# A prologue rearranged: warming matmuls, fold order, stack transfers on two queues

## The chip, the cores and the metric

The kernel runs on one core of one Trainium2 chip. The metric is the device time of one execution in microseconds, as the median of several runs. A profile comes from one further execution, whose own time and span are given.

## The reference

x is 8 sequences of 512 rows of 128 numbers (fp32). Four blocks follow each other, each as x = x + block(layernorm(x)):

```python
x = x + attn_a(layernorm(x))   # 16 heads of 8; k, v through a latent of 32; scores times decay
x = x + ffn(layernorm(x))      # sigmoid(xr W_r) * (relu(xk W_k)^2 W_v), xr, xk mix x with the row before
x = x + attn_b(layernorm(x))   # rotary, one shared key/value head, causal
x = x + ffn(layernorm(x))
# attn_a, without the clips:
k, v = x @ Wk, x @ Wv
latent = (k + v) @ W_down_kv
k_rec, v_rec = latent @ W_up_k, latent @ W_up_v
scores = (q @ k_rec.T) * scale * exp(-1e-4 * abs(i - j))
out = softmax(scores) @ v_rec @ Wo
```

## The kernel before

Everything stays on the chip. There are 16 jobs, one for each sequence and attention (8 of kind A, then 8 of kind B). Job n holds the scores, exponentials and products of its own attention and, between them, the auxiliary steps that finish job n-1 and prepare job n+1. Its work is cut into units (16 in kind A: 4 quads of heads by 4 tiles of keys). A unit is two pairs of heads. For each pair TensorE writes scores into one of three PSUM slots (L851, L854), VectorE multiplies the diagonal blocks by a table (L962), and ScalarE takes the exponential of 128x1024 numbers (L734). Two units later TensorE multiplies the result with v into `o_bank` (`products`, L892). The order of all of it is written out by hand, one instruction stream per engine, with semaphores between them.

The decay is folded into queries and keys. Each is multiplied by a growing and a falling table (`fold_up`, `fold_down`), which gives four variants: QM, QP, KP, KM. QM and KP serve the blocks on and right of the diagonal, QP and KM those left of it; unit 0 needs only QM and KP, unit 1 all four. Scores are formed from 16-bit parts for precision: each variant is rounded (`parts[v][:, 0]`), the rest is taken (`rest_part`, L580), and four transfers of 128 KB for each variant spread the two parts over the rows of a stack (`stack_terms`, L505): two of part 0 and two of part 1. Unit 0 waits for the eight transfers of QM and KP, unit 1 for the eight of QP and KM.

The prologue does job 0's share of this without cover. SP loads `pack_first` (identity and weights), `w_up`, the fold tables, the second x and the rest; ScalarE's queue loads the first x. TensorE folds the weights through (k + v) and the latent in four small steps (L902 to L908), each copied by ScalarE (L739). VectorE and POOL form the layer norm (POOL the root); TensorE transposes it (pre_xt, L797), ScalarE copies it (L713). Two warming matmuls (`keep_warm`, L898, into slot 2 and read by nobody), the q projection (L804), the key projection into `o_bank` (L914) and that of v (L917) follow, and then 20 warming matmuls. A matmul of fp32 shows as two instructions in the rows. VectorE folds QM, QP (L1280, L1281), KP, KM (L1283, L1284), ScalarE rounds QM, KP and KM (L742 to L746), POOL rounds QP. SP issues the transfers of QM, QP and KM, ScalarE's queue those of KP. `place_v` (L1037) puts v into its heads; slot 2 holds the projected v until then, so the third pair of scores waits for it.

The auxiliary steps all go through one PSUM bank, `aux_bank`, in a fixed order (`aux_steps`): in job 0 pre_xt after unit 2, q after 3, k after 4, norms after 7, v after 9. The semaphores `aux_filled` and `aux_emptied` count them.

Of the kernel before, what the change touches and what calls it, by code (L numbers as in the profile page):

```python
# [9 lines left out]
ALU = mybir.AluOpType  # L10
ACT = mybir.ActivationFunctionType
AX = mybir.AxisListType

P = 128
# [18 lines left out]
QM, QP, KP, KM = range(4)  # L33
# [100 lines left out]
def build(nc, dram, out):  # L134
    with ExitStack() as ctx:
        def sb(name, shape, dt=F32):
            return ctx.enter_context(nc.sbuf_tensor(name, shape, dt))

        def sem(name):
            return ctx.enter_context(nc.semaphore(name))  # L140

        X = sb("residual", [P, B, TILES, P])
        packs, w = {}, {}
# [14 lines left out]
        w_v_half = sb("w_v_half", [P, P])  # L158
        mu_rest = sb("mu_rest", [P, 2])
        minus_half = sb("minus_half", [P, TILES])  # L160

        ln_names = "mean_sum mean_dif m2_sum mean dif_sq var_p var_eps rstd".split()
        ln = {side: {n: sb(f"{side}_{n}", [P, TILES]) for n in ln_names} for side in ("pre", "post")}
# [36 lines left out]
        loaded = {pack: sem("loaded_" + pack) for pack in PACKS}  # L200
        up_loaded, x_first, x_second, x_rest = sem("up_loaded"), sem("x_first"), sem("x_second"), sem("x_rest")
        tables_loaded = sem("tables_loaded")
        pool_consts, dve_consts, mu_ready = sem("pool_consts"), sem("dve_consts"), sem("mu_ready")
        w_summed = sem("w_summed")

# [38 lines left out]
        def copied(n, name):  # L244
            return AUX_AT[n, name] + 1
# [254 lines left out]
        def stack_terms(eng, v, n, part):  # L500

            eng.wait_ge(parts_done[v] if part else rounded[v], n + 1)
            for term in range(TERMS):
                if PARTS_OF[v][term] == part:
                    eng.dma_start(stacks[v][n % 2][term:P:TERMS, :, :], parts[v][:, part, :])\  # L505
                       .then_inc(stacked[v][n % 2], 16)
# [15 lines left out]
        @block.sync  # L522
        def _(sp):
            xs = dram["x"].rearrange("b (t p) d -> p b t d", p=P)
            sp.dma_start(packs["first"][:], dram["pack_first"]).then_inc(loaded["first"], 16)
            sp.dma_start(w_up[:], dram["w_up"]).then_inc(up_loaded, 16)
            sp.dma_start(packs["fold"][:], dram["pack_fold"]).then_inc(loaded["fold"], 16)
            sp.dma_start(X[:, 1:2, :, :], xs[:, 1:2]).then_inc(x_second, 16)
            sp.dma_start(packs["rest"][:], dram["pack_rest"]).then_inc(loaded["rest"], 16)
            sp.dma_start(norm_sum[:], dram["norm_sum"]).then_inc(tables_loaded, 16)  # L530
            sp.dma_start(mask[:], dram["mask"]).then_inc(tables_loaded, 16)

            def stack(n):

                if n > 1:
                    sp.wait_ge(scores_done, 2 * unit_base(n - 1))
                if kind_of(n) == "A":
                    for v in (QM, QP, KP, KM):
                        if n or v != KP:
                            stack_terms(sp, v, n, 0)  # L540
                            stack_terms(sp, v, n, 1)
                    return
                sp.wait_ge(parts_done[KP], n + 1)
                sp.dma_start(stacks[KP][n % 2][64:P, 0, :], stacks[KP][n % 2][0:64, 0, :])\
                  .then_inc(stacked[KP][n % 2], 16)
                stack_terms(sp, QM, n, 0)
                stack_terms(sp, QM, n, 1)

            stack(0)
            sp.dma_start(X[:, 2:B, :, :], xs[:, 2:B]).then_inc(x_rest, 16)  # L550
            for n in range(JOBS):
                if n + 1 < JOBS:
                    stack(n + 1)
                else:
                    sp.wait_ge(aux_emptied, copied(JOBS - 1, "norms"))
                    sp.dma_start(norm_rows[0:1, 0, :], norms[0:32, :]).then_inc(norms_moved, 16)
                    sp.dma_start(norm_rows[0:1, 1, :], norms[32:64, :]).then_inc(norms_moved, 16)
                if n > B:
                    sp.wait_ge(x_done, n)
                    sp.dma_start(out[n - 1 - B].rearrange("(t p) d -> p t d", p=P), X[:, n - 1 - B, :, :])\  # L560
                      .then_inc(stored, 16)

            for half in range(2):
                tiles = slice(2 * half, 2 * half + 2)
                sp.wait_ge(last_done, half + 1)
                sp.dma_start(out[B - 1].rearrange("(t p) d -> p t d", p=P)[:, tiles], X[:, B - 1, tiles, :])\
                  .then_inc(stored, 16)
            sp.wait_ge(stored, 16 * (B + 1))
            general(sp, general_sync)

        def round_part(eng, v, n, ready):

            if n:
                eng.wait_ge(stacked[v][(n - 1) % 2], stacked_target(v, n - 1))
            eng.wait_ge(*ready)
            eng.tensor_copy(parts[v][:, 0, :], folded[v][:]).then_inc(rounded[v], 1)  # L576

        def rest_part(eng, v, n):
            eng.wait_ge(rounded[v], n + 1)
            eng.tensor_tensor(parts[v][:, 1, :], folded[v][:], parts[v][:, 0, :], ALU.subtract)\  # L580
               .then_inc(parts_done[v], 1)
# [120 lines left out]
        def _(act):  # L702
# [39 lines left out]
            act.activation(parts[QM][:, 0, :], folded[QM][:], ACT.Copy).then_inc(rounded[QM], 1)  # L742
            act.wait_ge(first_folded, 2)
            act.activation(parts[KP][:, 0, :], folded[KP][:], ACT.Copy).then_inc(rounded[KP], 1)
            act.wait_ge(first_k_taken, 1)
            act.activation(parts[KM][:, 0, :], folded[KM][:], ACT.Copy).then_inc(rounded[KM], 1)  # L746
            stack_terms(act, KP, 0, 0)
            stack_terms(act, KP, 0, 1)
            for n in range(JOBS):
                for u in range(UNITS[kind_of(n)]):  # L750
                    exponentials(n, u, 0)
                    exponentials(n, u, 1)
                    for at, name, halves in aux_steps(n):
                        if at == u and 1 in halves:
                            step(n, name)
                    if kind_of(n) == "B" and u == 8:
                        scale_previous_r(n)
# [5 lines left out]
        def _(pe):  # L763
# [129 lines left out]
                                         start=first, stop=final and kt == 3)  # L893
                last.then_inc(products_done, 1)

            def keep_warm(count):
                for _ in range(count):
                    pe.matmul(slots[2][:, 0:P], ident, ident, start=True, stop=True)  # L898

            pe.wait_ge(loaded["first"], 16)  # L900
            pe.wait_ge(w_summed, 1)
            pe.transpose(first_banks[0][:, 0:P], w_sum[:], ident).then_inc(w_made, 1)  # L902
            pe.wait_ge(w_taken, 1)
            pe.matmul(first_banks[1][0:LAT, 0:P], w["w_down"], w_sum_t[:], start=True, stop=True).then_inc(w_made, 1)
            pe.wait_ge(w_taken, 2)
            pe.wait_ge(up_loaded, 16)
            for i, up in ((2, UP_K), (3, UP_V)):
                pe.matmul(first_banks[i][:, 0:P], w_lat_t[:], w_up[:, up, :], start=True, stop=True).then_inc(w_made, 1)  # L908
            step(-1, "pre_xt")
            keep_warm(2)  # L910
            step(-1, "q")
            xs = ln["pre"]["xt"]
            pe.wait_ge(w_taken, 3)
# [3 lines left out]
                last = pe.matmul(first_banks[5][:, t * P:(t + 1) * P], xs[:, 1 + t * P:1 + (t + 1) * P], w_vv[:],  # L917
                                 start=True, stop=True)
            last.then_inc(first_v, 1)
            keep_warm(20)  # L920
            for n in range(JOBS):
                for u in range(UNITS[kind_of(n)]):
                    g = unit_base(n) + u
                    scores(n, u, 0)
                    scores(n, u, 1)
                    if g >= LAG:
                        products(g - LAG)
                    for at, name, halves in aux_steps(n):
                        if at == u:
                            step(n, name, halves)  # L930
# [17 lines left out]
        def _(dve):  # L948
# [291 lines left out]
            def bound(step):  # L1240
# [24 lines left out]
                if step == 3:  # L1265
# [2 lines left out]
                    dve.wait_ge(bound_step, 8)  # L1268
                    dve.tensor_copy(flag[:], flag_f[:]).then_inc(flag_done, 1)

            dve.memset(ln["post"]["xt"][:, 0:1], 0.0).then_inc(dve_consts, 1)
            dve.wait_ge(loaded["first"], 16)
            dve.tensor_tensor(w_sum[:], w["wk_a"], w["wv_a"], ALU.add).then_inc(w_summed, 1)
# [4 lines left out]
            dve.wait_ge(loaded["fold"], 16)  # L1278
            filled(-1, "q")
            dve.tensor_tensor(folded[QM][:], aux[:], w["fold_down"], ALU.mult).then_inc(first_folded, 1)  # L1280
            dve.tensor_tensor(folded[QP][:], aux[:], w["fold_up"], ALU.mult).then_inc(aux_emptied, 1)  # L1281
            dve.wait_ge(first_k, 1)
            dve.tensor_tensor(folded[KP][:], o_bank[:], w["fold_up"], ALU.mult).then_inc(first_folded, 1)  # L1283
            dve.tensor_tensor(folded[KM][:], o_bank[:], w["fold_down"], ALU.mult).then_inc(first_k_taken, 1)  # L1284
            rest_part(dve, KP, 0)
            dve.wait_ge(pool_consts, 11)
            dve.wait_ge(dve_consts, 1)
            place_v(-1)
            rest_part(dve, KM, 0)
            dve.wait_ge(x_second, 16)  # L1290
            ln_sums("pre", 1)
            ln_variance("pre", 2)
# [4 lines left out]
            n = JOBS  # L1297
# [112 lines left out]
```

## Time and profile before

| what | value |
|---|---|
| median of 3 runs | 563.74 us (563.23 to 563.87) |
| the profiled execution's own time | 564.2 us |
| its span | 562.3 us |
| mean granted clock of TensorE | 0.99 |
| TensorE busy | 514.0 us, 91% |
| ScalarE busy | 425.0 us, 76% |
| VectorE busy | 388.2 us, 69% |
| POOL busy | 339.1 us, 60% |

PE is TensorE, PEld its weight load, DVE is VectorE, ACT is ScalarE, POOL is GpSimd; SPq and ACTq are DMA issues on SP and on ScalarE. Times are microseconds from the span's start. Rows of a timeline give start, duration, engine, line, operation, names out<-in, shapes, count, and in brackets the idle time before it with what ended it; several instructions of a kind are merged into one row. The granted clock is a share of 2.4 GHz; 0.5 is 1.2 GHz.

### The profile page before, as it was taken

To read this page: it belongs to the slowest core of one execution; us is meant where nothing else is said; L and a number is where in the kernel's file an instruction comes from. 1 tells how busy PE (TensorE), PEld (TensorE's weight loads), DVE (VectorE), ACT (ScalarE), POOL (GpSimd) and SP (SyncE) were. 2 spreads that over 40 slices of the span, in tenths; PEclk is the share of its full clock that TensorE was granted. 3 is DMA by queue.
4 is the path that set the end of the run, shared out by engine and by line. 5 is a ranking of instruction groups with operands and counts; after the bars stand their busy time and mean duration, and the time that the engine had idled before them with its cause. 6 is when DMAs were issued, how large, how long until landed. Compare 5 with 4: busy or idle time off the path is not lost.

```text
span 562.3 us, 11727 instructions
## 1 busy us (share of the span) xinstructions
PE 514.0 (91%) x4599; PEld 205.5 (37%) x4599; DVE 388.2 (69%) x1021; ACT 425.0 (76%) x490; POOL 339.1 (60%) x357
## 2 busy tenths in 40 slices
PE   5699999999999999999998999999999999999873
PEld 3422323323233232332333343534444444444352
DVE  2547777777777777778777767676776758485763
ACT  2479888888988988888887777778686868687710
POOL 4654574776647766477473767768686767373311
PEclk9889999999999999999999999999999999999998
DMA  6732130220202203022001010101010100101000
GB/s 234 231 116 67 43 105 6 76 76 28 97 28 76 76 22 105 27 76 76 2 1 43 1 44 1 43 20 44 20 43 20 34 29 21 42 7 57 2 19 22
DMA packets 30681, 29.25 MB, mean 52 GB/s; under 512 B 3200, under 2 KB 29472, under 8 KB 30496
## 3 DMA queue, kind: packets, MB, share of 16 engines
q1 hardware_dynamic: 29520, 27.69, 15.0%
q8 instruction: 38, 0.62, 0.5%
q10 hardware_dynamic: 1104, 0.79, 0.4%
q14 instruction: 19, 0.16, 0.1%
HBM read 4.86 MB, written 2.10 MB: 12 GB/s over the span
## 4 chain that ended last, share of the span: by engine, by line
PE 61%; DVE 17%; ACT 14%; POOL 3%; issue 2%; SPq 1%; DMA 1%; DVEq 0%
PE o_bank L892 23%; ACT probs L734 13%; PE aux_bank L804 6%; PE scores L860 5%; DVE scores L962 5%; PE aux_bank L826 3%; PE aux_bank L818 3%; PE aux_bank L823 3%; PE scores L851 3%; PE aux_bank L808 3%; PE scores L854 3%; PE scores L867 2%; DVE mix_k L1080 2%; PE aux_bank L800 2%; POOL part_k L519 2%
## 5 line engine op out<-in xcount | busy, mean ns | idle before, releaser
L734 ACT ACTIVATE probs<-scores 128x1024 f32<-128x1024 f32 (+1 forms) x448 | 404.7, 968 | 102.0 <-DVE scores L962 94.9
L892 PE MATMUL o_bank<-probs,v_heads 128*32 128x512 f32 x1024 | 138.1, 611 | 2.5 <-DVE o_blocks L1045 1.8
L962 DVE TENSOR_TENSOR scores<-scores,pack_fold 128x256 f32<-128x256 f32 x256 | 104.1, 423 | 46.1 <-PE scores L854 43.0
L892 PE MATMUL o_bank<-probs,v_shared 128*32 128x512 f32 (+3 forms) x1024 | 88.6, 441 | 0.0
L854 PE MATMUL scores<-stack 32*128 32x256 f16 (+3 forms) x512 | 60.5, 298 | 6.4 <-ACT probs L734 5.7
L962 DVE TENSOR_TENSOR scores<-scores,pack_rest 128x256 f32<-128x256 f32 x128 | 50.0, 422 | 10.4 <-PE scores L860 9.3
L851 PE MATMUL scores<-stack 32*128 32x256 f16 (+2 forms) x384 | 43.2, 280 | 10.4 <-ACT probs L734 6.9
L617 POOL TENSOR_TENSOR residual<-gated,residual 128x512 f32<-128x512 f32 x15 | 19.1, 1276 | 54.5 <-DVE gated L1089 54.5
L580 POOL TENSOR_TENSOR parts<-folded,parts 128x512 f16<-128x512 f32 x38 | 44.5, 1172 | 9.7 <-ACT parts L742 6.7
L860 PE MATMUL scores<-stack 32*128 32x384 f16 (+2 forms) x384 | 47.4, 331 | 2.7 <-ACT probs L734 2.7
L512 POOL TENSOR_SCALAR pre_normed<-residual,pre_moments,pre_rstd 128x128 f32<-128x128 f32 x60 | 47.6, 804 | 2.6 <-POOL pre_rstd L598 2.5
L512 POOL TENSOR_SCALAR post_normed<-residual,post_moments,post_rstd 128x128 f32<-128x128 f32 x60 | 46.9, 794 | 1.6
L851 PEld LDWEIGHTS scores<-stack 32*128 32x128 f16 x384 | 14.8, 91 | 74.2 <-ACT probs L734 54.6
L598 POOL TENSOR_TENSOR post_rstd<-post_var_eps,minus_half 128x4 f32<-128x4 f32 x16 | 16.5, 1028 | 37.1 <-DVE post_var_eps L979 37.1
L598 POOL TENSOR_TENSOR pre_rstd<-pre_var_eps,minus_half 128x4 f32<-128x4 f32 x16 | 16.5, 1031 | 32.5 <-DVE pre_var_eps L979 32.5
L1089 DVE SCALAR_TENSOR_TENSOR gated<-gate,aux_bank 128x512 f32<-128x512 f32 x15 | 10.3, 688 | 34.7 <-PE aux_bank L826 34.7
L576 POOL CAST parts<-folded 128x512 f16<-128x512 f32 x37 | 22.6, 611 | 19.3 <-DVE folded L993 18.2
L860 PEld LDWEIGHTS scores<-stack 32*128 32x128 f16 x384 | 14.6, 90 | 49.0 <-ACT probs L734 25.1
L892 PEld LDWEIGHTS o_bank<-probs,v_heads 128*32 128x32 f32 x1024 | 20.6, 108 | 31.0 <-issue 27.6
L854 PEld LDWEIGHTS scores<-stack 32*128 32x128 f16 x512 | 19.9, 93 | 32.0 <-ACT probs L734 30.5
L892 PEld LDWEIGHTS o_bank<-probs,v_shared 128*32 128x32 f32 x1024 | 23.5, 108 | 21.7 <-issue 12.6
L612 POOL TENSOR_TENSOR act_k<-relu_k 128x512 f32<-128x512 f32 x15 | 15.6, 1040 | 26.0 <-DVE relu_k L1085 26.0
(123 smaller groups left out, 781.1 us busy)
## 6 DMA issues: line engine op xcount, KB each, us to landing
stack<-parts SPq DMA_DIRECT2D x156, 128.0 KB, 2.1
out_dram<-residual SPq DMA_DIRECT2D x7, 256.0 KB, 2.3
pack_rest<-pack_rest_dram SPq DMA_DIRECT2D x1, 1742.0 KB, 9.0
pack_fold<-pack_fold_dram SPq DMA_DIRECT2D x1, 576.0 KB, 4.7
stack<-parts ACTq DMA_DIRECT2D x4, 128.0 KB, 2.4
stack<-stack SPq DMA_DIRECT2D x8, 64.0 KB, 1.9
pack_first<-pack_first_dram SPq DMA_DIRECT2D x1, 272.0 KB, 3.3
residual<-x_dram ACTq DMA_DIRECT2D x1, 256.0 KB, 4.1
```

What stands on the lines that cost most here:

```text
L512: last = eng.tensor_scalar(t_["normed"][:, t, :], X[:, b, t, :], t_["moments"][:, t, 0:1], t_["rstd"][:, t:t + 1], ALU.subtract, ALU.mult)
L576: eng.tensor_copy(parts[v][:, 0, :], folded[v][:]).then_inc(rounded[v], 1)
L580: eng.tensor_tensor(parts[v][:, 1, :], folded[v][:], parts[v][:, 0, :], ALU.subtract)\
L598: pool.tensor_tensor(ln[side]["rstd"][:], ln[side]["var_eps"][:], minus_half[:], ALU.pow)\
L617: pool.tensor_tensor(xb(b), gated[:], xb(b), ALU.add).then_inc(x_done, 1)
L734: act.activation(dst, src, ACT.Exp, scale=scale / (LIFT * LIFT)).then_inc(exp_done, 1)
L804: last = pe.matmul(aux[:, cols], weight, ln["pre"]["xt"][:, pre_cols], start=True, stop=True)
L851: pe.matmul(slot[:, i * S:i * S + edge], stacks[KM][buf][rows, quad, keys], stacks[QP][buf][rows, quad, 0:edge], start=True, stop=True)
L854: last = pe.matmul(slot[:, i * S + edge:(i + 1) * S], stacks[KP][buf][rows, quad, keys], stacks[QM][buf][rows, quad, edge:S], start=True, ...
L860: last = pe.matmul(slot[:, i * S:i * S + S - kt * P], stacks[KP][buf][rows, 0, kt * P:(kt + 1) * P], stacks[QM][buf][rows, quad, kt * P:S] ...
L892: last = pe.matmul(o_bank[32 * j:32 * j + 32, q0:S], v, probs[:, g % 4, j, col:col + S - q0], start=first, stop=final and kt == 3)
L962: dve.tensor_tensor(blocks, blocks, table_ap(table, 2), op).then_inc(diag_done, 1)
```

## The change

A 128x128 tile `idle_tile` is set to zero by VectorE as its first instruction, and `keep_warm` multiplies this tile by itself instead of the identity, into a bank of choice. TensorE issues seven warming matmuls before anything is loaded, two after each of the first two steps of folding the weights, six before pre_xt, three instead of two before q, 19 instead of 20 before the first scores, and eight more, into `aux_bank`, between the scores of unit 0 and what follows. VectorE folds KP ahead of QP, rounds KM itself (ScalarE did) and places v behind the parts of KM. The two transfers of KM's part 0 go from SP to ScalarE's queue, which then issues six.

```diff
+        idle_tile = sb("idle_tile", [P, P])
+        idle_ready = sem("idle_ready")
...
                     for v in (QM, QP, KP, KM):
+
+                        if n or v not in (KP, KM):
+                            stack_terms(sp, v, n, 0)
                         if n or v != KP:
-                            stack_terms(sp, v, n, 0)
                             stack_terms(sp, v, n, 1)
...
             act.activation(parts[KP][:, 0, :], folded[KP][:], ACT.Copy).then_inc(rounded[KP], 1)
-            act.wait_ge(first_k_taken, 1)
-            act.activation(parts[KM][:, 0, :], folded[KM][:], ACT.Copy).then_inc(rounded[KM], 1)
             stack_terms(act, KP, 0, 0)
             stack_terms(act, KP, 0, 1)
+            stack_terms(act, KM, 0, 0)
...
-            def keep_warm(count):
+            def keep_warm(count, bank=slots[2]):
                 for _ in range(count):
-                    pe.matmul(slots[2][:, 0:P], ident, ident, start=True, stop=True)
-
+                    pe.matmul(bank[:, 0:P], idle_tile[:], idle_tile[:], start=True, stop=True)
+
+            pe.wait_ge(idle_ready, 1)
+            keep_warm(7)
             pe.wait_ge(loaded["first"], 16)
             pe.wait_ge(w_summed, 1)
             pe.transpose(first_banks[0][:, 0:P], w_sum[:], ident).then_inc(w_made, 1)
+            keep_warm(2)
             pe.wait_ge(w_taken, 1)
             pe.matmul(first_banks[1][0:LAT, 0:P], w["w_down"], w_sum_t[:], start=True, stop=True).then_inc(w_made, 1)
+            keep_warm(2)
             pe.wait_ge(w_taken, 2)
             pe.wait_ge(up_loaded, 16)
             for i, up in ((2, UP_K), (3, UP_V)):
                 pe.matmul(first_banks[i][:, 0:P], w_lat_t[:], w_up[:, up, :], start=True, stop=True).then_inc(w_made, 1)
+            keep_warm(6)
             step(-1, "pre_xt")
-            keep_warm(2)
+            keep_warm(3)
             step(-1, "q")
...
-            keep_warm(20)
+            keep_warm(19)
             for n in range(JOBS):
                 for u in range(UNITS[kind_of(n)]):
                     g = unit_base(n) + u
                     scores(n, u, 0)
                     scores(n, u, 1)
+                    if g == 0:
+
+                        pe.wait_ge(aux_emptied, copied(-1, "q"))
+                        keep_warm(8, aux)
...
+            dve.memset(idle_tile[:], 0.0).then_inc(idle_ready, 1)
             dve.memset(ln["post"]["xt"][:, 0:1], 0.0).then_inc(dve_consts, 1)
...
             dve.tensor_tensor(folded[QM][:], aux[:], w["fold_down"], ALU.mult).then_inc(first_folded, 1)
-            dve.tensor_tensor(folded[QP][:], aux[:], w["fold_up"], ALU.mult).then_inc(aux_emptied, 1)
             dve.wait_ge(first_k, 1)
             dve.tensor_tensor(folded[KP][:], o_bank[:], w["fold_up"], ALU.mult).then_inc(first_folded, 1)
+            dve.tensor_tensor(folded[QP][:], aux[:], w["fold_up"], ALU.mult).then_inc(aux_emptied, 1)
             dve.tensor_tensor(folded[KM][:], o_bank[:], w["fold_down"], ALU.mult).then_inc(first_k_taken, 1)
             rest_part(dve, KP, 0)
+            round_part(dve, KM, 0, (first_k_taken, 1))
+            rest_part(dve, KM, 0)
             dve.wait_ge(pool_consts, 11)
             dve.wait_ge(dve_consts, 1)
             place_v(-1)
-            rest_part(dve, KM, 0)
```

## Rows read from the trace of the kernel before

**Rows 1.** The page: span, TensorE's busy share, its granted clock in 40 slices.

```profile
span 562.3 us, 11727 instructions
...
PE 514.0 (91%) x4599; PEld 205.5 (37%) x4599; DVE 388.2 (69%) x1021; ACT 425.0 (76%) x490; POOL 339.1 (60%) x357
...
PEclk9889999999999999999999999999999999999998
```

**Rows 2.** The chain that ended last, 0 to 60 us: start, duration, what.

```profile
0.73 4.09 DMA residual<-x_dram
...
21.29 2.07 DMA stack<-parts
```

**Rows 3.** The timeline, 0 to 20 us.

```profile
0.80 0.06 DVE L1271 MEMSET post_xt<- 128x1 f32 x1 [0.80 <-PEq L1403]
...
4.47 0.44 PE L902 MATMUL scores<-pack_first,w_sum 128*128 128x128 f32 x1 [4.47 <-DVE w_sum L1273]
...
5.28 0.63 PE L904 MATMUL scores<-w_sum_t,pack_first 128*32 128x128 f32 x2 [0.37 <-ACT w_sum_t L739]
...
6.27 1.22 PE L908 MATMUL scores<-w_up,w_lat_t 32*128 32x128 f32 x4 [0.36 <-ACT w_lat_t L739]
...
8.67 1.12 PE L797 MATMUL aux_bank<-pack_first,pre_normed 128*128 128x128 f32 x4 [1.18 <-DVE pre_normed L512]
...
10.57 2.05 PE L804 MATMUL aux_bank<-pre_xt,pack_first 128*128 128x512 f32 x2
...
12.41 1.92 PE L914 MATMUL o_bank<-pre_xt,w_kk 128*128 128x512 f32 x2
...
14.11 7.78 SPq L505 DMA_DIRECT2D stack<-parts  x12
...
14.36 0.69 DVE L1283 TENSOR_TENSOR folded<-o_bank,pack_fold 128x512 f32<-128x512 f32 x1 [0.34 <-PE o_bank L914]
...
15.27 4.63 PE L898 MATMUL scores<-pack_first 128*128 128x128 f32 x40
...
15.75 2.60 ACTq L505 DMA_DIRECT2D stack<-parts  x4
```

**Rows 4.** The timeline, 20 to 60 us: TensorE, and one step of POOL.

```profile
20.47 0.40 PE L854 MATMUL scores<-stack 32*128 32x512 f16 x4 [0.57 <-DMA stack<-parts]
20.67 3.13 POOL L512 TENSOR_SCALAR pre_normed<-residual,pre_moments,pre_rstd 128x128 f32<-128x128 f32 x4
...
23.50 0.24 PE L851 MATMUL scores<-stack 32*128 32x128 f16 x4 [2.63 <-DMA stack<-parts]
...
32.90 1.06 PE L892 MATMUL o_bank<-probs,v_heads 128*32 128x512 f32 x8
...
34.45 1.12 PE L804 MATMUL aux_bank<-pre_xt,w_kk 128*128 128x512 f32 x2 [0.49 <-DVE folded L993]
...
58.49 0.66 PE L797 MATMUL aux_bank<-pack_first,pre_normed 128*128 128x128 f32 x4
```

**Rows 5.** The timeline of ScalarE, 20 to 60 us.

```profile
24.40 3.77 ACT L734 ACTIVATE probs<-scores 128x1024 f32<-128x1024 f32 x4 [1.10 <-DVE scores L962]
29.03 0.60 ACT L713 ACTIVATE pre_xt<-aux_bank 128x512 f32<-128x512 f32 x1 [0.86 <-PE aux_bank L797]
30.04 1.94 ACT L734 ACTIVATE probs<-scores 128x1024 f32<-128x1024 f32 x2 [0.41 <-DVE scores L962]
33.84 1.95 ACT L734 ACTIVATE probs<-scores 128x1024 f32<-128x1024 f32 x2 [1.86 <-DVE scores L962]
36.78 9.28 ACT L734 ACTIVATE probs<-scores 128x1024 f32<-128x1024 f32 x10 [0.99 <-DVE scores L962]
```

**Rows 6.** Windows: busy time of each engine, granted clock, DMA share, GB/s.

```profile
24.50:25.00 0.50, 0.00 (x0) 0.00 (x0) 0.50 (x2) 0.50 (x1) 0.50 (x2) 0.91 0.93 246
...
25.00:31.70 6.70, 6.22 (x33) 1.75 (x34) 1.23 (x4) 5.43 (x7) 0.80 (x1) 0.50 0.72 210
...
17.00:20.50 3.50, 2.93 (x30) 2.77 (x29) 2.33 (x11) 0.00 (x0) 1.40 (x2) 1.00 1.03 339
```

## The prediction, written before the change was run

> **What bounds the kernel now.** I read the page first [rows 1]: TensorE is busy 91% of a 562.3 us span, and its granted clock is lowest in slices 2 and 3. An average says nothing of an edit that touches only the first 25 us, so I went on to the chain that ended last, over the first 60 us [rows 2]. It is one unbroken path: the load of the first x (4.09 us), the layer norm, the q projection, the stack transfers issued one by one on the SP queue, and the landing of the last of them at 23.36. Then I read the timeline of the prologue [rows 3], those of TensorE and of ScalarE up to 60 us [rows 4, 5], and clock and DMA rate by stretch [rows 6].
>
> The reader is to see three things.
> First, TensorE works at its lower level in the prologue although no drop is recorded there: the q projection takes 2.05 us, the same shape 1.12 us at 34.45 [rows 3, 4]. The transposes take 1.12 against 0.66 us. From 15.27 on a warming matmul (two instructions) costs 4.63/20 = 0.23 us, twice that at the lower level [rows 3].
> Second, SP issues 12 stack transfers in 7.78 us, one each 0.65, from 14.11 on. Unit 0 starts at 20.47, when those of QM and KP have landed; unit 1 needs the last KM and starts at 23.50 [rows 3, 4].
> Third, in the nearly idle stretch before unit 1 the granted clock falls to 0.5 shortly before 25 and stays there until 31.7, with 6.22 of 6.70 us busy [rows 6]. Products of a unit, 1.06 us at the upper level [rows 4], then cost twice that, and ScalarE, which has 0.93 us of exponentials after 0.93 us when nothing disturbs it (9.28 for ten), stands idle 0.86 before its copy of pre_xt, then 0.41, 1.86 and 0.99 us. Only from 36.78 does it run through [rows 5].
>
> **The change, part by part.** I work it out as new start times.
>
> *Warming from the first microsecond.* The zero tile is ready soon after DVE's first instruction at 0.80 [rows 3], so TensorE starts at about 1.1. Seven warming matmuls at the lower level are 7 x 0.46 = 3.2 us, to about 4.4, where pack_first and w_sum arrive anyway: no cost. When does the clock rise? Before, the first fast instructions came after unbroken work from 10.57 to about 14.7, 4.1 us; the second rise came after 6.2 us of work at the lower level [rows 6]. From 1.1 that gives 5.2 to 7.3; I take 6.3. The Trainium skill (TensorE: Matmul & The Clock Gate, "What's actually happening") says the window in which the gate looks at TensorE runs freely and doesn't start with the kernel, so by it either end of that span can come in a run of the same kernel. The two rows, 2 us apart, agree.
>
> *Is pre_xt delayed?* Ahead of it TensorE now has 2+2+6 = 10 more warming matmuls. Wholly at the lower level that is 4.6 us, plus its own 0.44 + 0.63 + 1.22 = 2.3 for the folded weights [rows 3], 6.9 us from 4.47, until 11.4. What lies behind the rise is halved: the end is 4.47 + 3.45 + (rise - 4.47)/2, so 8.3 for a rise at 5.2, 8.8 at 6.3, 9.3 at 7.3. pre_xt started at 8.67, so it is late by 0 to 0.7, in the middle 0.2 to 0.3.
>
> *The path to the keys.* Transposes 0.66 instead of 1.12 save 0.46; q at 1.12 instead of 2.05 saves 0.93. The three warming matmuls (0.7) fit under ScalarE's copy of 0.60 [rows 5] and its waits. Against the delay the q projection ends 0.7 to 1.4 earlier; I take **1.1** (12.66 to 11.55). The key projection then ends at about 12.7 instead of 14.33, since its own 1.9 are halved too: **1.6**.
>
> *Folds and roundings on VectorE.* Folding KP ahead of QP costs KP nothing: it no longer waits for QP's fold, which filled the wait for the key projection before. QP's fold ends about 14.1, as late as before; but POOL rounds it behind rest QM, which is 1.1 early and goes to 14.2, so QP's parts are not held up. Rest KP now has three folds ahead of it: it ends at 12.7 + 1.9 + 0.7 = 15.3, when ScalarE has issued KP's first two transfers. KM's rounding goes from ScalarE to VectorE. The trace has no such copy there; I bound it by half and by twice a fold's 0.69 [rows 3] and take 0.7. KM's parts are then there at about 17.0 and SP reaches them at 18.2: hidden, by 1.2, at either bound. place_v moves behind them, to end near 17.8, and slot 2 is wanted at 21: hidden by 3. The sums of the second layer norm, behind it, start about as before.
>
> *Stack transfers.* SP issues 10 instead of 12 ahead of the end: 2 x 0.65 = **1.3**. Its first is 1.1 early, so the last is issued at 18.9 instead of 21.29 and lands, with 2.07 [rows 2], at 21.0 instead of 23.36: 2.4. ScalarE issues six instead of four, its last ending near 18.0; the first exponential is behind them but isn't due before 19.6: hidden. Unit 0 starts when KP's last has landed: it was issued at 17.7 (the last quarter of ScalarE's 2.60 from 15.75 [rows 3]) and unit 0 came 2.7 behind it, so now 17.7 - 1.65 + 2.7 = 18.75 instead of 20.47. Are the DMA engines full? With both queues issuing their share is 1.03 at 339 GB/s, from 17.0 to 20.5 [rows 6]. The Trainium skill (DMA: Bandwidth & Descriptors, "Issuing engines are not separate DMA queues") says that the issuing engines share the same 16 DMA engines; by it alone the move of two transfers to the other queue would give nothing in that stretch, and unit 1 would be 1.3 later than I sum. By the rows, 16 transfers of 128 KB at 0.39 us each are 6.2 us of engines, from about 14.5, so until 20.9: just within the 21.0 of the queue. If they don't overlap so well, add up to 1.3.
>
> *Warming between units 0 and 1.* Scores of unit 0 end at 19.15; 8 x 0.23 = 1.85 puts unit 1 at 21.05, when its stacks land: no cost at the full clock, up to 0.3 if the stacks were sooner. Unit 1 starts at 21.1 instead of 23.50, its first exponential at 22.0 instead of 24.40: **2.4**.
>
> *What the clock gives back.* TensorE is never idle for more than about 1 us from 1.1 on, so I let it stay at its upper level. With the durations at that level I lay out units 1 to 5: exponentials 2 to 5 run from 22.0 to 25.75. pre_xt's transposes follow the products of unit 0 at 24.3 (POOL's normed rows, a 3.13 us step [rows 4] that starts as now or 0.3 earlier, are there by 23.8), so the copy runs to 26.35 with no stall. q ends at 27.65; VectorE folds QM ahead of unit 4's diagonal, exponential 8 starts at 28.85 (stall 0.65). k waits for QP's fold and ends at 30.6; exponential 10 starts at about 31.75 (stall 1.0) and nothing stalls behind. It started at 36.78: 5.0 earlier, so 2.6 beyond the 2.4. Of 4.1 us of stalls 1.6 stay.
>
> From there both kernels have ScalarE running through [rows 5], and everything later waits for other engines only, so the shift stays. Sum: 1.1 + 1.3 + 2.6 = **5.0 us**. Profiled execution: 562.3 - 5.0 = 557.3 of span; its 564.2 become 559.2. The median of the runs lies 0.5 lower (563.74), so **558.7**.
>
> **Rivals.**
> *The clock falls again.* TensorE still has gaps near 18.5 and 22.5, and the 2.6 us of the last term hang on the clock. Before, it did nothing for 2.63 us and then little until 25 [rows 4]; now its gaps are about 1 at most. From 34 to 60 it works with gaps of 0.5 and more at the upper level. Then 563.7 - 2.4 = 561.3. Chance 0.12.
> *The DMA engines or the split queues hold unit 1.* The share near 1 speaks for it; against it, that it lasts only while both queues issue: behind it the last four of SP go out one each 0.65. Then unit 1 is at 22.4: 560.0. Chance 0.13.
> *Warming holds the work up (the slower side).* If matmuls on zeros left the clock at its lower level, pre_xt would start at 11.4, with the three more 3.0 us late, and the eight after unit 0 cost 3.7, so unit 1 starts near 27.5, 4.0 later: 567.8. It decides from a rise later than about 10. The 40 instructions on the identity, mostly zeros, ran fast, but the rise came before them. Chance 0.04.
> *The gain is given back*: a later wait in job 0 (POOL's normed rows, SP's transfers for job 1) that doesn't move. I found none that lies within 0.9 us of the path before 36.8. Then about 563.5. Chance 0.06.
>
> **How the numbers follow.** The forecast has 0.65: its own range, from the rise (0.4 either way), the stalls (0.6) and the rounding, is 557.7 to 559.7. With the two rivals on the fast side 557.3 to 561.5 leaves out less than 2 in 10. 0.2% is 1.1 us, about what can be told from no change. Faster than that: 0.65 + 0.12 + 0.13 = 0.90; same 0.06; slower 0.04.
>
> **What would show it.** q at about 10.4 taking near 1.1 us; ten SP issues before x's rest, the last stack at about 18.9; unit 0 at 18.8 and unit 1 at 21.1; no fall of the clock before the end; exponential 10 at about 31.8. The prediction is wrong if the clock is low anywhere between 20 and 35, if pre_xt starts behind 9.4, or if the same exponential is 5 us early and the end isn't.

## The result, and the profile after

| | before | changed |
|---|---|---|
| median of 14 executions each | 563.92 us | 561.93 us |
| lowest to highest | 562.75 to 564.95 | 559.99 to 563.54 |
| profiled execution, its span | 564.2, 562.3 us | 559.99, 558.0 us |

The ratio is 0.9963 (95% interval 0.9952 to 0.9974): 2.0 us faster. The forecast was 5.0 us faster, 558.7 us, with a range from 557.3 to 561.5; the measured 561.93 lies above it. The profiled execution alone is 4.3 us of span shorter. It is the shortest of the fourteen, so this profile by itself shows a kernel that most executions are not. Each execution's mean granted clock was recorded too: the six at 0.993 or more have a mean of 560.8 us, the eight below it 562.6.

The page of the changed kernel; it answers to [rows 1]:

```profile
span 558.0 us, 11828 instructions
...
PE 516.9 (93%) x4649; PEld 210.2 (38%) x4649; DVE 390.0 (70%) x1023; ACT 424.3 (76%) x489; POOL 339.8 (61%) x357
...
PEclk9999999999999999999998999999999999999998
```

Here the clock doesn't fall in slices 2 and 3, but slice 22 has an 8 where the kernel before has a 9. The timeline of the changed kernel, 0 to 24 us, which answers to [rows 3, 4]:

```profile
1.04 3.36 PE L901 MATMUL scores<-idle_tile 128*128 128x128 f32 x14 [1.04 <-DVE idle_tile L1283]
...
8.59 0.66 PE L800 MATMUL aux_bank<-pack_first,pre_normed 128*128 128x128 f32 x4
...
10.03 1.10 PE L807 MATMUL aux_bank<-pre_xt,pack_first 128*128 128x512 f32 x2
...
12.62 7.50 SPq L507 DMA_DIRECT2D stack<-parts  x10
12.71 4.41 PE L901 MATMUL scores<-idle_tile 128*128 128x128 f32 x38
13.40 5.05 ACTq L507 DMA_DIRECT2D stack<-parts  x6
14.86 1.37 DVE L580 CAST parts<-folded 128x512 f16<-128x512 f32 x1
19.63 0.40 PE L857 MATMUL scores<-stack 32*128 32x512 f16 x4 [2.51 <-DMA stack<-parts]
19.95 2.05 PE L901 MATMUL aux_bank<-idle_tile 128*128 128x128 f32 x16
21.98 0.24 PE L854 MATMUL scores<-stack 32*128 32x128 f16 x4
```

The q projection is fast and ends 1.5 us earlier. Ten issues on SP take 7.50 us, not 6.5. Warming ahead of unit 0 ends at 17.1 and TensorE then waits 2.51 us for KP's transfers. Unit 1 starts at 21.98, 1.5 us earlier than before; its last transfer had landed at 21.84, and the eight warming matmuls end at 22.0. ScalarE's timeline of the same kernel, against [rows 5]:

```profile
22.88 3.77 ACT L738 ACTIVATE probs<-scores 128x1024 f32<-128x1024 f32 x4 [0.42 <-DVE scores L974]
26.51 0.63 ACT L717 ACTIVATE pre_xt<-aux_bank 128x512 f32<-128x512 f32 x1
26.99 1.98 ACT L738 ACTIVATE probs<-scores 128x1024 f32<-128x1024 f32 x2
29.59 1.95 ACT L738 ACTIVATE probs<-scores 128x1024 f32<-128x1024 f32 x2 [0.61 <-DVE scores L974]
32.52 9.28 ACT L738 ACTIVATE probs<-scores 128x1024 f32<-128x1024 f32 x10 [0.98 <-DVE scores L974]
```

Exponentials are counted from 0, as in the prediction: unit 1's first is number 2, and the rows of ten begin with number 10. From number 2 to number 10 it takes 9.64 us, before 12.38: 2.74 given back by the clock. The two stalls that stay are 0.61 and 0.98 us (0.65 and 1.0 forecast). So exponential 10 starts 1.52 + 2.74 = 4.26 us earlier, nearly the difference of the two spans, 4.33.

That these two numbers are so close is luck. Two things behind exponential 10 cancel. First, the clock of the changed kernel falls once more, from 295.2 to 298.6 us, which the kernel before doesn't show. TensorE had just waited 1.24 us for VectorE; below that row is the window of the fall:

```profile
294.87 1.74 PE L823 MATMUL aux_bank<-mix_k,pack_rest 128*128 128x512 f32 x2 [1.24 <-DVE mix_k L1092]
...
295.20:298.60 3.40, 3.40 (x18) 0.34 (x16) 2.68 (x6) 2.78 (x4) 0.00 (x0) 0.50 0.18 59
```

From exponential 10 to the wo step in the tail (TensorE's product of the output weights, at 538.75 here and 541.92 before) it takes 506.23 us, before 505.14: 1.09 lost. Second, what follows VectorE's last instruction, the last write to DRAM and the end of the program, takes 4.2 us here and 5.3 before: 1.15 gained.

```profile
553.80 0.43 DVE L1332 TENSOR_TENSOR residual<-gated,residual 128x256 f32<-128x256 f32 x1
...
556.97 0.42 DVE L1318 TENSOR_TENSOR residual<-gated,residual 128x256 f32<-128x256 f32 x1
```

The first row is of the changed kernel (span 558.0), the second of the kernel before (562.3).

### The profile page after: what moved, and what is told of

Read it like the earlier page. It is cut to its first block, busy times and chain, and to the rows that moved or that the text cites. A ratio compares the mean times of both kernels' runs of the same rounds, so it can differ in the third digit from the quotient of the medians.

```text
span 558.0 us, 11828 instructions
## 1 busy us (share of the span) xinstructions
PE 516.9 (93%) x4649; PEld 210.2 (38%) x4649; DVE 390.0 (70%) x1023; ACT 424.3 (76%) x489; POOL 339.8 (61%) x357
## 3 DMA queue, kind: packets, MB, share of 16 engines
q1 hardware_dynamic: 29232, 27.42, 15.1%
## 4 chain that ended last, share of the span: by engine, by line
PE 63%; DVE 17%; ACT 14%; POOL 3%; issue 2%; DMA 1%; ACTq 0%; DVEq 0%
PE o_bank L895 23%; ACT probs L738 13%; PE aux_bank L807 6%; PE scores L863 5%; DVE scores L974 5%; PE aux_bank L829 3%; PE aux_bank L821 3%; PE aux_bank L826 3%; PE aux_bank L811 3%; PE scores L854 3%; PE scores L857 3%; PE scores L870 2%; PE aux_bank L823 2%; DVE mix_k L1092 2%; PE aux_bank L803 2%
## 5 line engine op out<-in xcount | busy, mean ns | idle before, releaser
L602 POOL TENSOR_TENSOR post_rstd<-post_var_eps,minus_half 128x4 f32<-128x4 f32 x16 | 16.5, 1031 | 37.1 <-DVE post_var_eps L991 37.1
L602 POOL TENSOR_TENSOR pre_rstd<-pre_var_eps,minus_half 128x4 f32<-128x4 f32 x16 | 16.5, 1033 | 33.5 <-DVE pre_var_eps L991 33.5
```

Source lines behind the costliest of these rows:

```text
L602: pool.tensor_tensor(ln[side]["rstd"][:], ln[side]["var_eps"][:], minus_half[:], ALU.pow)\
```

## The experiments

Theory A: the clock falls or doesn't by the luck of the moment, because TensorE still idles in the prologue. Theory B: what the long executions lose lies elsewhere, in the middle or in the tail. "Fill" below means 30 instead of 19 warming matmuls ahead of unit 0. Each batch had its own executions of the kernel before beside it (medians 563.3 to 564.0), so ratios are compared.

**The same kernel again.** No edit.

> The changed kernel, unaltered. Its profiled execution has a span of 558.0 us and a mean clock of 0.994, but the 14 executions spread over 559.99 to 563.54 us (spans 558.0 to 561.4), and those with a long span have a mean clock of 0.987 to 0.991. Theory A (the clock in the prologue is a matter of luck): in some executions the clock falls within the first 35 us, because TensorE still has idle stretches there (17.1 to 19.6 us above all), and 0.005 less of mean clock is about 5.6 us more at the lower level. Then the spread comes back here, and the profile, if it falls on a long execution, shows 0.5 somewhere between 17 and 35 us. Theory B: the loss lies elsewhere (a fall in the middle of the kernel or in its tail) and has nothing to do with the prologue; then a profile of a long execution has its first exponentials as early as the short one.

Measured: 561.19 us, ratio 0.9959 (0.9937 to 0.9980), 559.54 to 566.44. This profile fell on a longer execution, span 560.8. Its windows (busy time of each engine, then granted clock, DMA share, GB/s):

```profile
17.90:19.80 1.90, 0.00 (x0) 0.00 (x0) 1.68 (x10) 0.00 (x0) 0.01 (x1) 1.00 1.04 340
20.50:21.00 0.50, 0.50 (x6) 0.50 (x6) 0.50 (x2) 0.21 (x1) 0.40 (x2) 0.84 0.96 326
21.00:24.00 3.00, 3.00 (x22) 2.56 (x23) 0.08 (x1) 1.72 (x2) 3.00 (x4) 0.50 0.67 152
24.00:24.50 0.50, 0.40 (x7) 0.00 (x0) 0.46 (x2) 0.00 (x0) 0.50 (x2) 0.75 0.99 377
...
548.00:553.00 5.00, 4.69 (x16) 3.69 (x17) 2.30 (x4) 0.00 (x0) 0.51 (x1) 0.50 0.00 0
```

and its timeline around unit 1:

```profile
9.34 0.60 PE L800 MATMUL aux_bank<-pack_first,pre_normed 128*128 128x128 f32 x4
...
20.22 3.25 PE L901 MATMUL aux_bank<-idle_tile 128*128 128x128 f32 x16
23.40 0.30 PE L854 MATMUL scores<-stack 32*128 32x128 f16 x4
...
34.15 9.29 ACT L738 ACTIVATE probs<-scores 128x1024 f32<-128x1024 f32 x10 [0.98 <-DVE scores L974]
```

TensorE did nothing up to 19.89; at about 20.8, while it is busy again, the clock falls to 0.5, until about 24.2. The eight warming matmuls, meant to hold it up, now run at the lower level, take 3.25 instead of 2.05 us and hold up unit 1 to 23.40; exponential 10 starts 1.6 us later than in the other profile. The rise came later too: pre_xt at 9.34 instead of 8.59. And there is a second fall, behind 546 us, in the tail, which the change doesn't touch: the stretch from the wo step (539.43) to the start of the last matmuls takes 14.87 us here, 12.61 in both profiles above. The span is 2.8 us longer: 1.6 from the prologue (theory A), 2.3 from the tail (theory B), less 0.95 that the fall at 295 us had cost the other one. So both theories hold. There are three places where the clock falls in some executions; the middle one, which stands in 2 of the 17 profiles (after and f_restlate, about 1 us lost in each), was not filled in any run.

**Fill alone**, and the two halves of the change alone:

```diff
-            keep_warm(19)
+            keep_warm(30)
```

> 30 instead of 19 warming matmuls ahead of the first scores: 11 x 0.23 = 2.5 us more, which fills the idle stretch of 17.1 to 19.6 us and should not delay unit 0. Theory A: the executions draw together near the short ones, spans 558.0 to 559.0, mean clock 0.993 to 0.995, about 1.5 to 2 us below the changed kernel's median. Theory B: spread and median stay as those of the changed kernel, 561.9 within 0.5 us.

Measured: 559.39 us, 0.9937 (0.9916 to 0.9957). Five executions at 558.93 to 559.45, three at 561.5 to 563.2. Its profile has no fall in the prologue, and one behind 545 us.

> The kernel before with the fold order, VectorE's rounding of KM and the six transfers on ScalarE's queue, without any of the new warming. By the prediction: two issues less on SP, unit 1 1.3 us earlier, 562.6 us. A rival: the transfers share the DMA engines (the landings of KP's transfers became slower in the changed kernel, 3.2 us instead of 2.4), unit 1 gains less than 0.7 us and the time stays within 0.5 us of before. In either case the clock falls near 22 to 25 us as before.

Measured: 562.19 us, 0.9978 (0.9963 to 0.9993). Unit 1 at 22.14, so 1.36 us earlier; the clock falls at about 22.4 for 6.8 us. The prediction's side of the two, and 1.4 us less than the kernel before beside it.

> The kernel before with all of the new warming (zero tile, 7 + 2 + 2 + 6 + 3 + 19 + 8) and the old fold order and queues. By the prediction's sum 1.1 + 2.6 = 3.7 us faster, 560.2, if the clock stays up; by theory A a spread of 559.5 to 563.5 and a median near 562.3; unit 1 at about 22.3 us in a short execution.

Measured: 562.90 us, 0.9984 (0.9968 to 0.9999), 560.51 to 564.49. Unit 1 at 22.71; in the profile the clock falls at 24.8 and again behind 547 us. The median is 0.6 us above theory A's 562.3 and the range lies 1 us higher than its own; the sum's 560.2 is missed by 2.7 us.

**The tail filled too**, in four kernels:

```diff
-                keep_warm((6, 12, 4, 4, 0)[k])
+                keep_warm((10, 20, 10, 4, 2)[k])
```

> The kernel before, with more warming in its tail only (10, 20, 10, 4, 2 matmuls ahead of the five last steps instead of 6, 12, 4, 4, 0). Theory: there are two places where the clock can fall by luck of its moment, the prologue and the tail behind 540 us (there it fell for 6.8 us in three of six profiles and cost 2.2 us each time). With the tail filled, no fall before the last matmul; the executions draw together: median about 562.7, none above 564. Rival: the tail's fall is not made by its gaps, spread and median stay at 563.6.

Measured: 562.9 us, 0.9991 (0.9978 to 1.0004), 562.08 to 564.38. The range narrows a little, one execution is above the 564 expected as the highest, and the median is not told from before. The mean clocks say more: of the 100 executions of the kernel before in these batches, 29 have 0.983 or 0.984, at 564.0 to 566.1 us; of before_tail's eleven none is below 0.990. That fits a tail without a fall.

> The changed kernel with the same tail. What it has against before_tail is then the prologue alone. If the clock falls between 20 and 24 us in a share of the executions, they form two groups about 1.6 us apart (559.7 and 561.3); the ratio to before_tail is 0.9945 to 0.9965. Rival: the prologue isn't a matter of luck, one group only, at about 559.7.

Measured: 561.49 us, 0.9978 (0.9957 to 0.9998). Not two groups but a spread from 559.95 to 565.13, and two executions near 565 still have a clock of 0.984, though the tail is filled; where it fell in them is not known. Against before_tail's median that is 0.9975, less than expected. In its profile the clock falls at 21.1 us and rises at 27.9; the stretch between, in the windows:

```profile
21.50:27.00 5.50, 4.34 (x29) 1.44 (x28) 1.52 (x4) 4.29 (x5) 3.83 (x5) 0.50 0.97 257
```

Falls thus last 3.4 us in one execution and 6.8 in another, so their cost isn't one number. Nor is it for one length: from exponential 2 to 10 it takes 9.64 us where the clock stays up, and with 6.8 us at the lower level 11.06 here, 11.12 in before_tail, 11.87 in order_only and 12.38 in the kernel before.

> Both idle stretches filled: 30 warming matmuls ahead of unit 0 and the tail. By the theory neither fall is left: one group, all executions within 1 us, median 558.9 to 559.5. The predicted 558.7 was made for a kernel whose clock never falls. Rival: still 1.5 us of spread from the rise at 4.5 to 8 us.

Measured: 559.30 us, 0.9932 (0.9919 to 0.9945), five executions from 559.29 to 559.78. The windows of its profile show the clock at its upper level, where it stays from 6.3 to 555.9 us, and TensorE all but without a gap ahead of unit 0 (0.16 us):

```profile
12.80:19.80 7.00, 7.00 (x63) 6.80 (x61) 6.28 (x16) 0.64 (x2) 3.67 (x4) 1.00 0.68 223
20.00:40.00 20.00, 17.43 (x154) 5.88 (x158) 10.79 (x28) 17.16 (x19) 14.44 (x17) 1.00 0.56 173
540.00:554.00 14.00, 11.11 (x87) 9.84 (x85) 7.63 (x22) 1.20 (x2) 2.89 (x2) 1.00 0.03 9
```

In this profile the clock doesn't fall before the last matmul has run, and the median is 2.2 us below after_tail's beside it. Its repetition:

> The same kernel as fill30_tail, whose five timed executions lay at 559.29 to 559.78 with a clock of 0.999 in the profile. If its clock never falls before the end: 559.3 within 0.3 and no execution above 560.5. If those five were luck: a second group near 561 as in the changed kernel.

Measured: 559.87 us, 0.9939 (0.9921 to 0.9957); five executions at 559.16 to 560.12, one at 562.04, where none above 560.5 was expected. Two have a clock of 0.993 instead of 0.998 or more, those at 560.12 and 562.04. The falls are rarer, not gone.

> As the one before, without the eight warming matmuls between units 0 and 1. They end at about 22.4 us, unit 1's stacks land at about 21.7: without them unit 1 starts up to 0.7 us earlier when the clock stays up. Against it, TensorE is then idle from 20.5 to 21.7 and in the gaps of unit 1: if the clock needs the cover it falls in a share of the executions, the median rises by 1 us or more and the spread comes back. By the first reading 558.5, by the second 560.

Measured: 562.49 us, 0.9984 (0.9972 to 0.9996). Without the eight matmuls between units 0 and 1 this kernel is 2.6 to 3.2 us slower, which is more than the second reading said (560). Its timeline and windows:

```profile
20.16 0.40 PE L857 MATMUL scores<-stack 32*128 32x512 f16 x4 [0.43 <-DMA stack<-parts]
22.22 0.24 PE L854 MATMUL scores<-stack 32*128 32x128 f16 x4 [1.66 <-DMA stack<-parts]
```

```profile
22.50:23.00 0.50, 0.12 (x4) 0.00 (x0) 0.35 (x2) 0.49 (x1) 0.50 (x2) 0.98 0.96 168
23.00:29.50 6.50, 5.91 (x36) 1.52 (x36) 2.04 (x6) 5.11 (x6) 2.51 (x3) 0.50 0.80 227
```

Without them unit 1 starts at 22.22, with them at 22.29: they delay nothing while the clock is up. Here the clock fell at 23.0, behind an idle stretch of 1.66 us and within one of 0.42.

**Order, queues and early warming, from the filled kernel.** KM's first two transfers back to SP:

```diff
-                        if n or v not in (KP, KM):
+                        if n or v != KP:
                             stack_terms(sp, v, n, 0)
...
-            stack_terms(act, KM, 0, 0)
```

> The base with KM's first two transfers back on SP (12 + 4), the fold order and VectorE's rounding kept. If SP's issues bound unit 1: 1.3 us later. If the DMA engines do: unit 1 within 0.4 us, and unit 0 starts earlier, because KP's transfers no longer share with KM's; 559.3 to 559.8.

Measured: 561.42 us, 0.9952 (0.9933 to 0.9971). Unit 1 at 23.25, 1.0 us later than in the filled kernel (1.2 later than in its repetition), with 0.99 us of waiting for a transfer; and the clock falls at 24.7. So with twelve issues on SP they bound unit 1, and the time contains the cost of a fall as well.

> Base of this batch: the changed kernel with both idle stretches filled, 559.3 us, clock up throughout, unit 1 at 22.3 us. Here the old fold order, ScalarE's rounding of KM and 12 + 4 transfers come back, so the difference is what the order and the queues are worth with a clock that doesn't fall. The prediction's step says 1.3 us (two issues): 560.6. Rival: the first SP issues stall anyway (a 1.4 to 1.6 us long issue at 14.6 us in every kernel that starts its transfers early), and the end is set by the DMA engines: 559.7 to 560.0.

Measured: 561.2 us, 0.9956 (0.9939 to 0.9974), 559.95 to 564.13. Unit 1 at 22.73: order, rounding and queues together are worth 0.44 us of its start against fill30_tail (22.29) and 0.72 against its repetition (22.01). Unit 1 is 0.52 earlier than in f_sp12, but that is no price of the fold order: one long issue on SP took 1.68 us there and 1.30 here, and the same kernel's two profiles already have 1.64 and 1.21. What order and rounding cost is not shown. Nor is all of the spread the clock's: seven executions with one mean clock, 0.998, lie between 559.95 and 561.33. One other part is the end of the program, which took 4.0 to 4.3 us behind VectorE's last instruction in 14 of the 17 profiles and 5.1 to 5.3 in three (before, warm_only, f_delay).

> f_oldorder with 11 instead of 8 warming matmuls between units 0 and 1, which fills the 0.64 us that TensorE waits for the last transfers. f_oldorder's profile shows a fall at 24.2 us and its executions spread over 4 us (561.2). If the idle time ahead of unit 1 decides over the clock, they draw together at 559.7 to 560.0 and the difference to 559.3 is the worth of the fold order and the queues: 0.4 to 0.7 us, not the 1.3 of the prediction. If not (the gap of 1.36 us behind unit 1 decides), the spread stays.

Measured: 561.42 us, 0.9965 (0.9952 to 0.9977). The profile has no fall in the prologue and a span of 557.6, yet the executions spread over 3.4 us. Filling the wait ahead of unit 1 isn't enough; TensorE's next wait, 1.36 us behind unit 1, stays and is 1.0 in the new order. That this second gap decides was not tried alone.

> The base without the warming of the first 10 us (no 7 + 2 + 2 + 6, two instead of three ahead of q, 26 ahead of unit 0). The q projection then takes 2.05 us again and the first transfer leaves 1.2 us later. The prediction's step gives that 1.1 us: 560.4. Rival: the long issue near 14.6 us vanishes when the transfers start later (it is absent from the three profiles that start them at 13.8 or later), so most of the 1.2 us is not there to lose: 559.5 to 559.8.

Measured: 560.39 us, 0.9944 (0.9925 to 0.9963). The q projection takes 2.05 us and exponential 10 starts at 33.79 instead of 32.83. The time is the first expectation's, but by luck. The last stack transfer lands at 22.37, in the filled kernel at 22.16, and KP's last at 20.13, there at 19.82: the transfers lose 0.2 to 0.3 us and not 1.1, as the rival said. The rest comes from my filler, which ended at 21.0 and held unit 0 until 20.94, 0.8 us behind KP's landing.

> The base with the bulk load (pack_rest, 1742 KB, and the two small tables) issued behind job 0's transfers instead of ahead of them, 27 warming matmuls ahead of unit 0. If the long issue near 14.6 us comes from that load's traces in the queues, it vanishes; the last SP issue leaves at 18.7 instead of 19.8 and unit 1 starts at 21.3 or earlier, as first predicted: 558.3 to 558.6. If it has another cause, SP's fourth issue still takes 1.5 us and the time stays at 559.3, or is longer where the later load delays the tables.

Measured: 559.93 us, 0.9927 (0.9903 to 0.9951). SP's fourth issue still takes 1.73 us: the bulk load isn't the cause. Its profile has the fall in the middle, at 295.7 us.

> The filled kernel with the transfers held back by about 1.1 us (11 instead of 6 warming matmuls ahead of pre_xt, 25 instead of 30 ahead of unit 0), nothing else changed. If the long issue belongs to the moment (ends near 16.3 us whatever the transfers do), it vanishes or shrinks below 0.3 us, the last SP issue leaves at 19.8 to 20.0 as in the undelayed kernel, and the time stays within 0.3 us of 559.3: the early start was worth nothing. If it belongs to the transfers, it moves along, and the time rises by the delay, to 560.4.

Measured: 561.21 us, 0.9952 (0.9935 to 0.9969). The last SP issue starts at 20.17, as against 19.79 and 19.26 in the undelayed kernel's two profiles, and unit 1 at 22.38 against 22.29 and 22.01. The transfers began only 0.5 to 0.7 us later. A long issue (1.39 us) is there again, now SP's second, and ends at 15.5, earlier than in the undelayed kernel (16.5 and 15.9). The time says nothing here, because unit 1 now had 0.87 us of idle time ahead of it and the clock fell at 25.4.

The long issue did move, and the trace shows with what. The program is itself loaded piece by piece while it runs, by queues that the profile calls "instruction" (q8 and q14, 39 and 18 packets in the changed kernel). There one such load of 16 KB (0.02 MB in the row) lies among the stack transfers, from 14.44 to 15.79 us; from 14 to 17 us:

```profile
q8 instruction: 1, 0.02, 2.8%
```

The long issue begins just behind its start, at 14.62, and ends at 16.21. All 13 profiles with a long issue have such a load, which starts at 13.9 to 15.1, and the long issue ends 0.3 to 0.4 us behind its end; in f_delay the load comes first of all, at 13.85. The four without (before, before_tail, order_only, f_noearly) have no such load between 0 and 27 us. The kernels with early warming run more instructions ahead of the transfers, so the load probably comes earlier by that. No run moved the load alone, so that it makes the issue long is likely and not shown.

## Why the prediction was wrong

*Warming and pre_xt.* Right: late by 0 in one profile and 0.7 in another, the bounds given. The rise itself came at 5.0 and 7.2 us there, and at 4.0 in after_tail, a little ahead of the 5.2 to 7.3 forecast. The Trainium skill (TensorE: Matmul & The Clock Gate, "What's actually happening") says that the gate looks in a window that runs freely of the kernel; two executions of one kernel with pre_xt at 8.59 and 9.34, and falls at 20.8, or not at all before the end of the prologue, agree.

*q and the keys.* q ends 1.5 us earlier instead of 1.1, the keys 2.35 instead of 1.6: better than summed.

*Stack transfers: this step failed in its size.* I had the last SP issue at 18.9 and unit 1 at 21.1; they were at 19.5 and 21.98, although SP began 0.4 earlier than I had it. One issue took 1.59 us, of 0.60 otherwise:

```profile
14.62 1.59 SPq L507 DMA_DIRECT2D stack<-parts  x1
14.97 1.25 ACTq L507 DMA_DIRECT2D stack<-parts  x1
```

All kernels with early warming show such an issue on SP, ending between 15.5 and 16.5, beside a load of instructions (see f_delay); before, before_tail, order_only and f_noearly, whose transfers begin at 13.8 or later, do not. So of the 1.5 us by which the transfers began earlier 1.0 is lost in this issue. The prediction had no term for it. Landing took 2.9 and 3.2 us (medians, SP and ScalarE) instead of 2.1 and 2.4, at 342 GB/s. The Trainium skill (DMA: Bandwidth & Descriptors, "Issuing engines are not separate DMA queues") says the engines are shared; the longer landings agree, but two transfers on the other queue were still worth 1.0 us (f_sp12), since SP's issues, not the engines, end last. The rival "transfers hold unit 1" was thus partly true, with 0.9 of the 1.3 us I gave it: the last issue left 0.6 later than I had it and took 0.25 longer to land. (The prediction's sum of the engines' work is also off by a little: 14.5 + 6.2 is 20.7, not 20.9.)

*What the clock gives back.* Right where the clock stays up: 2.74 against 2.6.

*That the clock stays up: the step that failed most.* I wrote that TensorE is never idle for more than about 1 us from 1.1 on. The filler ahead of unit 0 ended at 17.1, because everything ahead of it was earlier, while the transfers were later than summed: 2.5 us of nothing, as long as before's 2.63. In after_again the clock fell behind it, and the eight warming matmuls, for which I had "no cost at the full clock", held unit 1 until 23.40, 1.3 us behind the last landing (22.10). I gave the rival "the clock falls again" 0.12 and priced it at 561.3 for every execution. It is an outcome of single executions, and it has three places; two of them, near 295 us and in the tail, stood in no term. With them the medians, 561.9 and 561.2, are about where the rival was. Filling the gap (and the tail) gave 559.3 to 559.9, near the 558.7 that was forecast for a clock that never falls; what is missing there is about the 0.9 of the transfers.

*The starting point.* I argued from one profile of before, and it was at the expensive end twice. Its fall came at 24.9, behind unit 1's start, and cost the 2.74 us that the term of 2.6 takes back; in before_tail and order_only falls as long, at 22.5 and 22.4, cost 1.5 and 2.2. And its end of the program was 1.2 us longer than in most profiles. The 100 executions of before all have a mean clock of 0.993 or less, and the filled kernel's mostly 0.997 to 0.999, so each of them may well hold one fall; what it costs varies, and one profile doesn't show it.

The slower rival didn't come: matmuls on zeros raised the clock too, at 5.0 us in one profile and 7.2 in another. "From there the shift stays" held only in part: in the profiled execution 1.1 us went again at 295 us, and the shorter end of the program hid it. The sign of being wrong, "the clock is low anywhere between 20 and 35", was met in after_again.

Still open: whether the load of instructions makes the issues long; what filling the gaps near 295 us would give, where TensorE waits 1.24 us for VectorE in the kernels with and without a fall there; why the fall lasts 3.4 us in one execution and 6.8 in another; and how much of the spread that is left in before_tail and f_oldorder_mid11 comes from the prologue, as only one profile of each exists.

## What to carry to other kernels

A filler is only as good as its end: after speeding up what lies ahead of it, check in the new timeline that it still reaches the wait it was cut for, and let it reach a little beyond. Warming that begins after a long idle stretch can be caught at the lower level and then holds the work up (here 3.25 us instead of 2.05). Instructions that are added also move the moments at which the program itself is loaded; look in the new trace at what such a load now meets. Where an effect depends on the moment, read the clock of every execution beside its time before arguing from one profile; the shortest execution is not the kernel. When a gain at one point equals the gain at the end, look between them all the same: here a loss and a gain of 1.1 us lay there.

## What the runs showed of the hardware

The clock can fall while TensorE has been busy again for 0.9 us (idle to 19.89, fall near 20.8 in after_again). In fill30_tail_nomid it fell 0.8 us behind an idle stretch of 1.66 us, and in the changed kernel at 295.2, 0.3 us behind one of 1.24 us (the same wait stands in fill30_tail, ahead of 295.1, without a fall). A load of 16 KB of instructions among transfers from SBUF to SBUF went with issues of 1.1 to 1.7 us on SP instead of 0.6. VectorE's conversion of 128x512 numbers from fp32 to fp16 in SBUF took 1.37 us beside a busy POOL, twice a fold's 0.69: the far end of the bound given.
